# A new order of the engines' work in a software pipeline of sequences, with the logits in another PSUM bank

### What is the reference?

```python
out = _layernorm(x, g1, b1); x = x + out @ (sf_w * mask).T + sf_b
out = _layernorm(x, g2, b2)
q, k, v = heads(out @ wq.T + bq), heads(out @ wk.T + bk), heads(out @ wv.T + bv)
att = relu(einsum('bhqd,bhkd->bhqk', q, k) / sqrt(D)) * causal
att = att / (sum(att, -1) + 1e-9)
x = x + merge(einsum('bhqk,bhkd->bhqd', att, v)) @ wo.T + bo
out = _layernorm(x, g3, b3)
x = x + relu(out @ ff1_w.T + ff1_b) @ ff2_w.T + ff2_b
x = _layernorm(x_in + x)                      # end of the attention block
logits = x @ wg.T; scores = softmax(logits)   # 32 experts in 8 groups
# best 4 groups, best 4 experts of them; weights renormalised; capacity 1280 tokens per expert
y = sum over chosen experts: (silu(x @ w1[e]) * (x @ w3[e])) @ w2[e] * weight
x = _layernorm(x + y + (silu(x @ sw1) * (x @ sw3)) @ sw2)
```

### What does the change do?

Most steps get other slots; the logits go to LB, and half of the feed-forward's first products from LC to LA; the four parts of its second product lie in four slots. ScalarE writes only the bf16 queries and keys, and VectorE makes the rest straight from the bank, so that LA is held until both have read it; the query scale moves into the weights. In ScalarE's slots the save of the context comes last, and `x2T` between the queries and the keys.

```diff
-PE_AT = {"t1": -18, "sf": -15, "t2": -10, "q": -9, "k": -7, "v": -5, "pv": (5, 6, 7, 7), "by_token": 9, "ct": 27, "wo": 29, "t3": 35, "ff1": (36, 37, 37, 38), "ff2": (41, 41, 42, 42), "t4": 48, "logits": 52, "counts": 66}
-ACT_AT = {"n1T": -18, "n2T": -10, "q_out": -9, "k_out": -7, "q_part2": -7, "k_part2": -6, "save": 6, "ctT": 28, "n3T": 35, "h1": (36, 37, 37, 38), "x2T": 48, "exp": 55}
-DVE_AT = {"stats0": -23, "aggr0": -22, "norm0": -19, "x1": -15, "stats1": -14, "aggr1": -13, "norm1": -11, "v_out": -3, "den": 9, "rden": 10, "ctx": 11, "xm": 29, "stats2": 31, "aggr2": 32, "norm2": 34, "xf": 42, "stats3": 43, "aggr3": 45, "norm3": 47, "lg": 52, "group_max": 53, "group_top": 54, "group_four": 55, "group_mark": 56, "group_left": 57, "masked": 58, "top": 59, "top_four": 60, "top_mark": 61, "sel": 62, "weight_sum": 63, "row": 64, "pos": 67, "carry": 68, "slots8": 68, "idx": 69}
-POOL_AT = {"xsf": -21, "rstd0": -22, "rstd1": -12, "x1b": -8, "xfb": -8, "q_less1": -8, "k_less1": -6, "q_less2": -6, "k_less2": -5, "rstd2": 32, "xs": 31, "rstd3": 46, "row": 69, "scatter": (73, 74, 74, 75, 77, 77, 78, 78, 78, 79, 80, 81, 82, 83, 84, 85)}
+PE_AT = {"t1": -17, "sf": -15, "t2": -10, "q": -9, "k": -7, "v": 0, "pv": (5, 6, 7, 7), "by_token": 9, "ct": 27, "wo": 28, "t3": 35, "ff1": (36, 37, 38, 38), "ff2": (41, 42, 43, 44), "t4": 53, "logits": 54, "counts": 66}
+ACT_AT = {"n1T": -17, "n2T": -10, "q_out": -9, "k_out": -7, "q_part2": -8, "k_part2": -5, "save": 7, "ctT": 27, "n3T": 35, "h1": (36, 37, 38, 38), "x2T": 53, "exp": 57}
+DVE_AT = {"stats0": -22, "aggr0": -21, "norm0": -18, "x1": -15, "stats1": -14, "aggr1": -13, "norm1": -11, "q_rest": -9, "k_rest": -7, "v_out": 0, "den": 9, "rden": 10, "ctx": 11, "xm": 28, "stats2": 29, "aggr2": 30, "norm2": 33, "xf": 44, "stats3": 45, "aggr3": 46, "norm3": 49, "lg": 54, "group_max": 55, "group_top": 56, "group_four": 57, "group_mark": 58, "group_left": 59, "masked": 60, "top": 61, "top_four": 62, "top_mark": 63, "sel": 64, "weight_sum": 65, "row": 66, "pos": 66, "carry": 67, "slots8": 67, "idx": 68}
+POOL_AT = {"rstd0": -21, "xsf": -20, "rstd1": -12, "x1b": -8, "xfb": -8, "q_less2": -7, "k_less2": -4, "rstd2": 31, "xs": 31, "rstd3": 47, "row": 68, "scatter": (69, 70, 73, 74, 75, 75, 77, 77, 78, 78, 80, 81, 82, 83, 84, 85)}
...
-                    if c := due(b, s, POOL_AT["q_less1"]):
-                        pool.wait_ge(q01_ready, c.n + 1)
-                        nc.gpsimd.tensor_tensor(QF[:, :], QF[:, :], QP[0][:, :], ALU.subtract
-                                                ).then_inc(qr_ready, 1)
...
+                    if c := due(b, s, DVE_AT["q_rest"]):
+                        dve.wait_ge(q01_ready, c.n + 1)
+                        after(dve, q3_ready, c.n)
+                        nc.vector.scalar_tensor_tensor(out=QF[:, :], in0=LA[:, :], scalar=BQS[:, :], in1=QP[0][:, :],
+                                                       op0=ALU.add, op1=ALU.subtract).then_inc(qr_ready, 1)
...
-                        nc.scalar.activation(QF[:, :], LA[:, :], ACT.Identity, bias=BQS[:, :],
-                                             scale=DH ** -0.5)
-                        nc.scalar.activation(QP[0][:, :], LA[:, :], ACT.Identity, bias=BQS[:, :],
-                                             scale=DH ** -0.5).then_inc(q01_ready, 1)
+                        nc.scalar.activation(QP[0][:, :], LA[:, :], ACT.Identity, bias=BQS[:, :]).then_inc(q01_ready, 1)
...
-            LA_USERS = {"t1": (n1T_ready, 1, 1), "logits": (lg_ready, 1, 1), "sf": (x1_ready, 1, 1),
-                        "t2": (n2T_ready, 1, 1), "q": (q01_ready, 1, 1), "k": (k01_ready, 1, 1),
+            LA_USERS = {"t1": (n1T_ready, 1, 1), "sf": (x1_ready, 1, 1),
+                        "t2": (n2T_ready, 1, 1), "q": (qr_ready, 1, 1), "k": (kr_ready, 1, 1),
                         "v": (v_ready, 1, 1), "counts": (pos_ready, 1, 1)}
-            LB_USERS = {"ct": (ctT_ready, 1, 1), "wo": (xm_ready, 1, 1),
+            LB_USERS = {"logits": (lg_ready, 1, 1), "ct": (ctT_ready, 1, 1), "wo": (xm_ready, 1, 1),
                         "t3": (n3T_ready, 1, 1), "ff2": (xf_ready, 1, 1)}
...
-                (LB_USERS, LC_USERS)[i % 2][f"ff1_{i}"] = (h1_ready, FFC, i + 1)
+                (LB_USERS, LA_USERS)[i % 2][f"ff1_{i}"] = (h1_ready, FFC, i + 1)
```

### What did one profiled run look like?

How to read it: one execution, slowest core, us unless ns; L and a number is a source line. 1 busy time by engine, 2 the same in 40 slices (tenths; PEclk the granted TensorE clock), 3 DMA queues, 4 the chain that set the end, 5 groups by cost and what they waited for, 6 DMA issues and landing times. The chain is left out here.

```text
span 1316.7 us, 23356 instructions
## 1 busy us (share of the span) xinstructions
PE 979.2 (74%) x7728; PEld 580.5 (44%) x7728; DVE 723.8 (55%) x2691; ACT 524.8 (40%) x852; POOL 850.2 (65%) x932
## 2 busy tenths in 40 slices
PE   3678887888888988898888740699788688695054
PEld 1234444444434443444344420477565566463011
DVE  5456666577667766776666540355443444333087
ACT  2445544455564556555545310233232233231025
POOL 3222445666766676667666677377777777777677
PEclk9999988899998999999999865799898899898589
DMA  3676676533443344344424121776446446531197
GB/s 81 172 186 178 170 204 163 165 113 115 129 128 109 120 126 125 91 142 124 118 88 139 58 70 63 213 209 203 138 138 186 148 131 179 161 100 52 50 389 247
DMA packets 232228, 188.43 MB, mean 143 GB/s; under 512 B 19888, under 2 KB 210480, under 8 KB 232112
## 3 DMA queue, kind: packets, MB, share of 16 engines
q1 hardware_dynamic: 124336, 96.91, 25.3%
q10 hardware_dynamic: 85248, 47.79, 13.2%
q0 software_dynamic: 22528, 42.24, 9.7%
HBM read 63.59 MB, written 98.11 MB: 123 GB/s over the span
## 5 line engine op out<-in xcount | busy, mean ns | idle before, releaser
L1093 POOL DMA_INDIRECT y<-OUTB,IDS x320 | 307.4, 961 | 116.1 <-issue 95.0
L368 POOL DMA_INDIRECT slots<-ROWS,IDX x256 | 250.8, 980 | 70.0 <-issue 70.0
L902 PE MATMUL O<-ATT,VONE 128*9 128x512 f32 (+3 forms) x2048 | 178.8, 445 | 24.9 <-ACT ATT L714 24.6
L501 DVE SCALAR_TENSOR_TENSOR ATT<-SC,CAUSAL 128x512 f32<-128x512 f32 x256 | 164.2, 683 | 57.1 <-PE SC L870 57.0
L711 ACT ACTIVATE ATT<-SC 128x1024 f32<-128x1024 f32 x128 | 130.6, 1020 | 128.2 <-PE SC L870 124.9
L1131 ACT ACTIVATE SH<-SC 128x256 f32<-128x256 f32 (+1 forms) x128 | 62.8, 491 | 206.3 <-PE LA L1254 153.4
L870 PE MATMUL SC<-QS,KS 64*128 64x128 bf16 (+1 forms) x2048 | 130.0, 242 | 17.7 <-DMA KS<-KP 9.2
L870 PEld LDWEIGHTS SC<-QS,KS 64*128 64x128 bf16 x2048 | 62.2, 97 | 135.7 <-issue 102.9
L349 POOL TENSOR_TENSOR VE<-MV,EPS 128x4 f32<-128x4 f32 x64 | 12.8, 200 | 159.7 <-DVE MV L478 159.6
L1262 PE MATMUL LC<-W,HT 128*128 128x128 f32 x384 | 63.5, 309 | 59.2 <-DVE HT L1189 59.2
L1262 PEld LDWEIGHTS LC<-W,HT 128*128 128x128 f32 x384 | 59.3, 218 | 81.4 <-DVE HT L1189 72.3
(11 more groups left out here) (190 smaller groups left out, 1919.1 us busy)
## 6 DMA issues: line engine op xcount, KB each, us to landing
LIST<-slots SPq DMA_DIRECT2D x32, 810.0 KB
slots<-FILL ACTq DMA_DIRECT2D x64, 324.0 KB, 4.5
y<-FILL ACTq DMA_DIRECT2D x32, 512.0 KB
Y<-y SPq DMA_DIRECT2D x16, 1024.0 KB, 12.0
QS<-QP SPq DMA_DIRECT2D x96, 128.0 KB
KS<-KP SPq DMA_DIRECT2D x96, 128.0 KB
W<-in_w_dram SPq DMA_DIRECT2D x96, 64.0 KB
slots<-FILL ACTq DMA_DIRECT2D x32, 162.0 KB
```

What stands on the lines that cost most here:

```text
L368: pool.indirect_dma_start(out=slots[:, :], out_offset=bass.IndirectOffsetOnAxis(ap=IDX[f.par][:, tile, k:k + 1], axis=0), in_=ROWS[f.par][ ...
L501: last = nc.vector.scalar_tensor_tensor(out=att_diagonal(hg, side, h), in0=SC[:, 2 * (s % 2) + side, :].rearrange("p (k q) -> p k q", k=TI ...
L902: last = nc.tensor.matmul(O[32 * i:32 * i + DH + 1, key * P:SEQ], VONE[b.par][:, key, 4 * hg + i, :], att, start=key == 0, stop=key == 2)
L1093: pool.indirect_dma_start(out=y4[:, :], out_offset=bass.IndirectOffsetOnAxis(ap=IDS[q][:, tile:tile + 1], axis=0), in_=OUTB[q][:, tile, :] ...
```

### What were the times without the change?

| | |
|---|---|
| median of 3 runs | 1317.12 us (1314.0 to 1318.48) |
| profiled execution | 1318.5 us, span 1316.7 us |
| busy in the span: TensorE, VectorE, ScalarE, GpSimd | 979.2, 723.8, 524.8, 850.2 us |
| the same from 400 to 500 us | 85.66, 71.45, 54.18, 66.99 us |
| granted TensorE clock from 400 to 500 us | 0.95 |

### Faster or slower?

The edit saved 2.3% of the run time.

The changed kernel takes 1287.61 us (1286.95 to 1288.02, 4 runs) against 1317.8 us before: a ratio of 0.9765, 95% interval 0.9741 to 0.979, or 30 us less. The profiled execution took 1286.95 us with a span of 1285.2 us.

The account below looks back on a forecast made before the run. TensorE was taken to set the pace while the sequences run. Gains of 1.9 + 0.8 + 1.1 = 3.8 us less 1.6 us left about 2.2 per sequence, 35 us over 16: 1282 us, range 1262 to 1310.

Parts of the forecast that it names:

- The two stalls that were to go: TensorE's waits at the logits product, about 1.9 us per sequence, and the normalised rows' transposes, about 1.1, were to go.
- The clock: The key product behind the logits' stall runs at 1058 ns a matmul, not 644; ending this saves 0.8 us per sequence.
- The new hops: Rows' transposes, copy and logits in neighbouring slots, key product, output projection: an estimated 1.6 us per sequence taken back.
- Work moved to VectorE: VectorE takes on two operations that GpSimd had; neither was to bound, and no size was given.
- The sum: About 2.2 us less for each of 16 sequences, 35 us; the expert part after them keeps its length.
- The way to the other side: Neighbours each stall TensorE 1.5 us at three places, clock falls: sequence 1 us longer, 1333 us; chance of slower 0.13.

Follow-up runs that it names:

- The kernel with the 1.55 us: The kernel before with only the change to the expert choice: logits in LB, rows' normalisation, transposes, logits and choice in other slots; 1312.01 us, ratio 0.994.

### Why was the prediction right?

The main cause of the 30 us is the place of one copy in ScalarE's order. Before, ScalarE stood 1.58 us in the save of the context, for value products that TensorE makes one slot later, while the query product lay finished in bank LA and its eviction, the copy that frees the bank, stood behind the save. Moving only that save one slot later and to the slot's end, in the kernel before, took 39 us off (1278.9 us, ratio 0.9703); putting only that save back, in the changed kernel, gave the whole gain up (1325.6 us, ratio 1.0046 to the kernel before).

The Trainium skill, "TensorE: Matmul & The Clock Gate", section "Architectural detail: the array is 16× 32×32, not 1× 128×128", says that the queues of ScalarE and VectorE are strictly first in, first out. The trace agrees: the query product ended at 505.37 us (504.24 + 1.13), and its eviction began at 507.01, behind the save.

- **The two stalls that were to go.** The forecast was 1.9 us per sequence for the logits, 1.1 us for the transposes of the normalised rows. Both are 0.0 from 300 to 600 us of the trace after. The reason given, a bank shared by queries and logits and an eviction held behind the save, was right as to the mechanism. It did not say that the save alone would do; it named the bank first. The logits in the other bank alone gained 24 us (1294.5 us), but this and the 39 us of the save are not to be added: both keep TensorE from standing while LA is read late. No run has both and nothing else of the change, so how far they overlap is argued from the waits.
- **The clock.** The forecast took 0.8 us per sequence, from the slow key product alone. It was 1.3 us: TensorE's busy time for the same products fell from 38.2 to 36.9 us while the granted clock rose from 0.96 to 1.00. One trace in which both levels occur with the same order gave 1.3 us as well (129.24 against 133.12 us for three sequences). In the kernel before the half clock lasts beyond the key product: the scores behind it took 0.61 us, where eight such products at full clock take 0.40.
- **The new hops.** For steps that now follow each other closely the forecast took back an estimated 1.6 us. New waits came to 3.2 us per sequence, twice that, and the largest are not the ones named: the third norm's transposes wait 1.1 us and the context's 0.75 us for VectorE, the output projection 0.4 us, while the logits and the key product wait for nothing. Older waits that shrank by 1.2 us, which the forecast had not counted, and the 0.5 us more from the clock made up for it. That these errors cancel is luck.
- **Work moved to VectorE.** The forecast said that the two operations that VectorE takes on would not bind. One of them holds others back: VectorE stands 1.95 us for the keys' eviction before it makes the keys' rest, the third norm follows only then, and TensorE waits for that norm. It looks like the fault of the save again, on another engine; this is read from the trace and not tried.
- **The sum.** 2.2 us per sequence were forecast, and 2.2 measured in the steady part (44.4 to 42.2; the forecast's 43 us for a sequence was read too low, but its sum does not use it). Of the 35 us that this gives for 16 sequences, 31 arrived at the last scatter, and not evenly. The third key product comes 5.0 us later (104.0 us against 99.0): the start of the pipeline is slower. From there to the last one 35.1 us are gained, 7.5 of them in a single interval, from the fifth to the sixth (53.9 to 46.4 us), in which the rows' transposes had once waited 6.1 us. So the total is in part luck as well. The experts kept their length, as forecast.
- **The way to the other side,** 1333 us if new neighbours stall and the clock falls, did not come about, but it lay near: the changed kernel with the save in its old place took 1325.6 us. With the logits back in LA it took 1299.2 us; there six of nine steady sequences took 1.5 us longer, at a granted clock of 0.96.

So with the save in place the rest of the change gained nothing: 1278.9 us with the save alone against 1287.6 us with all of it. Little of this lies in the steady part, where a sequence takes 42.0 us with the save alone and 42.2 with all of the change. Most lies at the start: the third key product begins at 98.5 us with the save alone and at 104.0 with all of it. Up to there TensorE waits 8.5 us for the stacked keys with the save alone and 14.7 us with all of the change, whose value products, moved from slot -5 to slot 0, come behind that wait and no longer fill it. This is read from the traces and not tried by itself; nor was the saving of ScalarE's and GpSimd's work measured cleanly.

### What carries over to other kernels?

When a bank is released late, look first at what its reader does just ahead in its own order: an operation there that waits for a third engine holds the bank as well, and here moving it behind cost nothing that the run shows. Measure each part of a large reordering alone; here moving one copy gained more than the whole. And count a stall of the engine that sets the pace together with the clock that it may lose.

### What did the runs show of the hardware?

TensorE's clock fell with very short stalls, and not always. With the key product waiting 1.55 us in every sequence, the granted clock was 1.00 over three sequences and 0.96 over the six that followed. With the logits waiting 0.93 us it was 1.00 in one sequence and 0.96 in the next. In the changed kernel it stayed at 1.00 over four sequences with single waits of up to 1.6 us. The kernel with the 1.55 us spread from 1299.69 to 1315.37 us between runs, and its fastest run had the highest mean clock (0.917, the others 0.905 to 0.911); the changed kernel, which keeps its clock in the steady part, spread from 1286.95 to 1288.02. The Trainium skill, "TensorE: Matmul & The Clock Gate", section "A second HAM failure mode: psum-queue depth-cycling", says that small idle times between groups of matmuls can make the clock swing between half and full; these traces agree: behind the stall of 1.92 us in the kernel before, the key product took 2.07 us instead of 1.13 for its two matmuls.
